# Attention weights times linear rows in three products of high and low parts

### What is the reference?

```python
B, S, H, L = (32, 256, 384, 2)
...
for l in range(L):
    m_left = jnp.einsum('bsh,oh->bso', h, W_left[l])
    m_right = jnp.einsum('bsh,oh->bso', h, W_right[l])
    u_left = jnp.einsum('bih,bjh->bij', h, m_left) / temper
    u_right = jnp.einsum('bih,bjh->bij', h, m_right) / temper
    u = u_left * adj_tri + u_left * diag_mask + u_right * jnp.swapaxes(adj_tri, 1, 2)
    delta_exp_u = jnp.exp(u) * adj
    attention = delta_exp_u / (jnp.sum(delta_exp_u, axis=2, keepdims=True) + 1e-10)
    h_lin = jnp.einsum('bsh,oh->bso', h, W_lin[l]) + b_lin[l]
    ctx = jnp.matmul(attention, h_lin)
    h = jax.nn.relu(_layer_norm(ctx, ln_a[l], ln_b[l]))
```

### Which lines change?

In step X the attention weights and the linear rows are each split in a high part (a copy to float32r by ScalarE, steps EH and HH) and a low part (a subtraction by GpSimd, steps EL and HL). TensorE then makes hi x hi, hi x lo and lo x hi for both node blocks, six float32r matmuls in place of two fp32 ones. The column of ones moves to the high part of the linear rows. All five order tables and the bank table are laid out anew with the added steps, and the scratch that the DMA descriptors may take is set to 1024.

```diff
 TENSOR_ORDER = (
-    (2, "G", 1, 2), (3, "S", 4), (2, "H", 1, 0), (3, "S", 5), (3, "P", 1), (2, "H", 1, 1), (3, "P", 2),
-    (2, "U", 1, 0), (2, "U", 1, 1), (3, "P", 3), (3, "S", 6), (3, "P", 4), (3, "S", 7), (3, "P", 5), (3, "O", 0),
-    (2, "X", 1, 0), (2, "X", 1, 1), (1, "G", 0, 0), (3, "P", 6), (1, "G", 0, 1), (1, "G", 0, 2), (1, "H", 0, 0),
-    (3, "S", 8), (1, "H", 0, 1), (2, "CT", 0), (2, "CT", 1), (1, "U", 0, 0), (3, "S", 9), (1, "U", 0, 1),
-    (2, "QK", 0), (3, "S", 10), (3, "P", 7), (3, "S", 11), (2, "QK", 1), (1, "X", 0, 0), (3, "P", 8),
-    (1, "X", 0, 1), (3, "O", 1), (3, "P", 9), (2, "V", 0), (3, "P", 10), (1, "T", 1, 0), (3, "P", 11), (2, "V", 1),
-    (1, "T", 1, 1), (3, "O", 2), (2, "S", 0), (2, "S", 1), (1, "G", 1, 0), (3, "Y", 0), (2, "S", 2), (0, "T", 0, 0),
-    (3, "Y", 1), (0, "T", 0, 1), (1, "G", 1, 1), (2, "S", 3), (2, "P", 0), (2, "QK", 2),
+    (3, "P", 3), (3, "S", 7), (1, "G", 0, 0), (2, "X", 1, 0), (2, "X", 1, 1), (1, "G", 0, 1), (3, "P", 4),
+    (1, "G", 0, 2), (3, "O", 0), (1, "H", 0, 0), (3, "S", 8), (1, "H", 0, 1), (3, "P", 5), (1, "U", 0, 0),
+    (2, "CT", 0), (3, "S", 9), (2, "CT", 1), (3, "P", 6), (1, "U", 0, 1), (3, "S", 10), (2, "QK", 0), (3, "P", 7),
+    (3, "S", 11), (2, "QK", 1), (1, "X", 0, 0), (3, "P", 8), (1, "X", 0, 1), (3, "O", 1), (2, "V", 0), (3, "P", 9),
+    (3, "P", 10), (1, "T", 1, 0), (3, "P", 11), (1, "T", 1, 1), (2, "V", 1), (3, "O", 2), (1, "G", 1, 0),
+    (2, "S", 0), (3, "Y", 0), (2, "S", 1), (3, "Y", 1), (1, "G", 1, 1), (2, "S", 2), (1, "G", 1, 2), (2, "QK", 2),
+    (2, "S", 3), (1, "H", 1, 0), (2, "P", 0), (1, "H", 1, 1), (2, "S", 4), (2, "S", 5), (1, "U", 1, 0),
+    (1, "U", 1, 1), (0, "T", 0, 0), (0, "T", 0, 1), (2, "S", 6), (2, "P", 1), (2, "P", 2),
 )
 SCALAR_ORDER = (
 ...
 GPSIMD_ORDER = (
-    (3, "ACC"), (0, "LNXp"), (2, "E", 1, 0), (2, "E", 1, 1), (2, "X", 1, 0), (2, "X", 1, 1), (2, "CLp"),
-    (1, "MASK"), (1, "E", 0, 0), (1, "E", 0, 1), (1, "X", 0, 0), (1, "X", 0, 1),
+    (2, "E", 1, 1), (2, "EL", 1, 0), (2, "EL", 1, 1), (2, "X", 1, 0), (2, "X", 1, 1), (1, "MASK"), (2, "CLp"),
+    (1, "HL", 0, 0), (1, "HL", 0, 1), (1, "E", 0, 0), (1, "E", 0, 1), (1, "EL", 0, 0), (1, "EL", 0, 1),
+    (1, "X", 0, 0), (1, "X", 0, 1), (0, "LNXp"), (2, "ACC"), (1, "HL", 1, 0), (1, "HL", 1, 1), (1, "E", 1, 0),
 )
 SYNC_ORDER = (
 ...
@@ -161,8 +163,12 @@
         hT_lo = sb("hT_lo", [P, KC, NODES], F32R)
         g_hi = sb("g_hi", [P, KC, 2 * NODES], F32R)
         g_lo = sb("g_lo", [P, KC, 2 * NODES], F32R)
-        h_lin = sb("h_lin", [P, NB, H + 2])
+        h_lin = sb("h_lin", [P, NB, H])
+        h_lin_hi = sb("h_lin_hi", [P, NB, H + 2], F32R)
+        h_lin_lo = sb("h_lin_lo", [P, NB, H], F32R)
         att = sb("att", [P, NB, 3 * P])
+        att_hi = sb("att_hi", [P, NB, NODES], F32R)
+        att_lo = sb("att_lo", [P, NB, NODES], F32R)
         z = sb("z", [P, NB, H])
         x1 = sb("x1", [P, NB, H])
         stats = sb("stats", [P, NB, 6])
@@ -230,6 +236,10 @@
         u_masked = by_layer("u_masked", NB)
         u_exp = by_layer("u_exp", NB)
         att_ready = by_layer("att_ready", NB)
+        att_hi_ready = by_layer("att_hi_ready", NB)
+        att_split = by_layer("att_split", NB)
+        lin_hi_ready = by_layer("lin_hi_ready", NB)
+        lin_split = by_layer("lin_split", NB)
         z_stats = by_layer("z_stats", 2 * NB)
         z_std = by_layer("z_std", NB)
         z_eps = by_layer("z_eps", NB)
@@ -428,6 +438,17 @@
                         pool.wait_ge(u_exp[l].sem, u_exp[l].at(g, j + 1))
                         pool.tensor_tensor(att[:, j, 0:NODES], att[:, j, 0:NODES], adj_tr[:, j, :], ALU.mult)\
                             .then_inc(att_ready[l].sem, 1)
+                    elif kind == "EL":
+                        _, l, j = step
+                        pool.wait_ge(att_hi_ready[l].sem, att_hi_ready[l].at(g, j + 1))
+                        pool.tensor_tensor(att_lo[:, j, :], att[:, j, 0:NODES],
+                                           att_hi[:, j, :].bitcast(F32), ALU.subtract).then_inc(att_split[l].sem, 1)
+                    elif kind == "HL":
+                        _, l, s = step
+                        pool.wait_ge(lin_hi_ready[l].sem, lin_hi_ready[l].at(g, s + 1))
+                        pool.tensor_tensor(h_lin_lo[:, s, :], h_lin[:, s, :],
+                                           h_lin_hi[:, s, 0:H].bitcast(F32), ALU.subtract)\
+                            .then_inc(lin_split[l].sem, 1)
                     elif kind == "X":
                         _, l, s = step
                         pool.wait_ge(z_stats[l].sem, z_stats[l].at(g, 2 * s + 2))
...
-            pool.memset(h_lin[:, :, H:H + 2], 1.0).then_inc(consts, 1)
+            pool.memset(h_lin_hi[:, :, H:H + 2].bitcast(F32), 1.0).then_inc(consts, 1)
...
@@ -478,6 +499,14 @@
                         act.wait_ge(u_masked[l].sem, u_masked[l].at(g, j + 1))
                         act.activation(att[:, j, 0:NODES], att[:, j, 0:NODES], ACT.Exp, scale=float(H) ** -0.5)\
                             .then_inc(u_exp[l].sem, 1)
+                    elif kind == "EH":
+                        _, l, j = step
+                        act.wait_ge(att_ready[l].sem, att_ready[l].at(g, j + 1))
+                        act.activation(att_hi[:, j, :], att[:, j, 0:NODES], ACT.Copy).then_inc(att_hi_ready[l].sem, 1)
+                    elif kind == "HH":
+                        _, l, s = step
+                        act.wait_ge(gnn_free[l].sem, gnn_free[l].at(g, tile_index("H", s) + 1))
+                        act.activation(h_lin_hi[:, s, 0:H], h_lin[:, s, :], ACT.Copy).then_inc(lin_hi_ready[l].sem, 1)
                     elif kind == "CT":
                         s = step[1]
 
@@ -833,13 +862,20 @@
                     elif kind == "X":
                         _, l, s = step
                         if s == 0:
-                            pe.wait_ge(gnn_free[l].sem, gnn_free[l].at(g, tile_index("H", NB)))
-                            pe.wait_ge(att_ready[l].sem, att_ready[l].at(g, NB))
-                        for j in range(NB):
-
+                            pe.wait_ge(lin_hi_ready[l].sem, lin_hi_ready[l].at(g, NB))
+                            pe.wait_ge(att_hi_ready[l].sem, att_hi_ready[l].at(g, NB))
+                        att_parts, lin_parts = (att_hi, att_lo), (h_lin_hi, h_lin_lo)
+                        terms = [(a, b, j) for a, b in ((0, 0), (0, 1), (1, 0)) for j in range(NB)]
+                        for i, (a, b, j) in enumerate(terms):
+                            if s == 0 and j == 0 and b == 1:
+                                pe.wait_ge(lin_split[l].sem, lin_split[l].at(g, NB))
+                            if s == 0 and j == 0 and a == 1:
+                                pe.wait_ge(att_split[l].sem, att_split[l].at(g, NB))
                             col = (s if j == 0 else 1 - s) * P
-                            ins = pe.matmul(tile[:, 0:H + 1], att[:, j, col:col + P], h_lin[:, j, 0:H + 1],
-                                            start=j == 0, stop=j == NB - 1)
+
+                            cols = H if b else H + 2
+                            ins = pe.matmul(tile[:, 0:cols], att_parts[a][:, j, col:col + P], lin_parts[b][:, j, 0:cols],
+                                            start=i == 0, stop=i == len(terms) - 1)
                         ins.then_inc(gnn_full[l].sem, 1)
                     elif kind == "CT":
                         s = step[1]
@@ -936,7 +972,7 @@
                                   a["L1_gnn_bv"][None], a["L1_gnn_bo"][None]]),
     }
     arrays = {k: np.ascontiguousarray(t) for k, t in arrays.items()}
-    nc = bacc.Bacc("TRN2", target_bir_lowering=False, num_devices=1)
+    nc = bacc.Bacc("TRN2", target_bir_lowering=False, num_devices=1, dynamic_dma_scratch_size=1024)
     args = [nc.dram_tensor(k, t.shape, mybir.dt.from_np(t.dtype), kind="ExternalInput").ap() for k, t in arrays.items()]
     args.append(nc.dram_tensor("out", (GRAPHS, NODES, H), F32, kind="ExternalOutput").ap())
     build(nc, *args)
```

More of the change, by code:

```diff
@@ L44 @@
 TENSOR_ORDER = (
[8 rows of a table removed]
[8 rows of a table added]
 )
 SCALAR_ORDER = (
[9 rows of a table removed]
[10 rows of a table added]
 )
 VECTOR_ORDER = (
[12 rows of a table removed]
[12 rows of a table added]
 )
 GPSIMD_ORDER = (
-    (3, "ACC"), (0, "LNXp"), (2, "E", 1, 0), (2, "E", 1, 1), (2, "X", 1, 0), (2, "X", 1, 1), (2, "CLp"),
-    (1, "MASK"), (1, "E", 0, 0), (1, "E", 0, 1), (1, "X", 0, 0), (1, "X", 0, 1),
[3 rows of a table added]
 )
 SYNC_ORDER = (
-    (0, "ldx"), (3, "stack", 2), (2, "ldres"), (1, "ldat"), (1, "ldan"), (2, "stack", 0), (2, "ldac"),
-    (2, "stack", 1), (3, "store"),
+    (0, "ldx"), (1, "ldat"), (2, "stack", 0), (2, "ldac"), (2, "stack", 1), (0, "ldan"), (3, "store"), (1, "ldres"),
+    (2, "stack", 2),
 )
 BANK = {
[8 rows of a table removed]
[8 rows of a table added]
 }
```

### What does the profiler show before the change?

The page is one execution under the profiler, slowest core; times in us unless marked ns, Lnnn a source line. Parts: engine busy times, 40 slices in busy tenths (PEclk is TensorE's granted clock), DMA queues, the critical chain, the costliest instruction groups (busy, mean ns, idle before and its releaser), DMA issues.

```text
span 1906.7 us, 46635 instructions
## 1 busy us (share of the span) xinstructions
PE 1836.7 (96%) x13568; PEld 1674.3 (88%) x13568; DVE 1621.5 (85%) x5334; ACT 1245.7 (65%) x3495; POOL 335.6 (18%) x585
## 2 busy tenths in 40 slices
PE   3799999999999999999999999999999999999976
PEld 3788999999999999998999899999999999999865
DVE  5788888988888988889888888898888898888865
ACT  1157667667666767766767766766766676776666
POOL 1121112111112211111211111211111221111110
PEclk9899999999999999999999999999999999999987
DMA  5177555567655557655557755556765555764554
GB/s 172 40 101 108 80 78 86 88 99 107 86 87 75 90 92 107 96 81 78 90 84 107 107 78 77 86 88 99 107 86 87 75 90 92 107 96 74 79 76 61
DMA packets 149892, 171.51 MB, mean 90 GB/s; under 512 B 9825, under 2 KB 137569, under 8 KB 149857
## 3 DMA queue, kind: packets, MB, share of 16 engines
q1 hardware_dynamic: 149856, 171.09, 58.4%
HBM read 57.80 MB, written 12.58 MB: 37 GB/s over the span
## 4 chain that ended last, share of the span: by engine, by line
PE 94%; DMA 2%; DVE 2%; ACT 1%; issue 1%; SPq 0%; POOL 0%; DVEq 0%; ACTq 0%; POOLq 0%
PE ps_bank L765 63%; PE ps_bank L884 9%; PE ps_bank L841 9%; PE ps_bank L896 5%; PE ps_bank L874 5%; PE ps_bank L806 2%; DMA qk_stack<-qk_parts 1%; PE ps_bank L848 1%; DMA prob_t<-in_w 1%; SPq L329 0%; ACT prob L507 0%; ACT prob L516 0%; ACT prob_t L527 0%; DVE w_lo_left L553 0%; DVE stats L581 0%
## 5 line engine op out<-in xcount | busy, mean ns | idle before, releaser
L507 ACT ACTIVATE prob<-neg_t,neg_max 128x256 f32<-128x256 f32 x768 | 382.6, 502 | 72.0 <-DVE neg_max L709 48.9
L516 ACT ACTIVATE prob<-prob,row_scale 128x256 f32<-128x256 f32 x768 | 343.8, 502 | 74.0 <-DVE row_scale L730 74.0
L709 DVE CUSTOM_DVE_ANT_0 neg_t<-ps_bank,adj_c 128x256 f32<-128x256 f32 x768 | 290.0, 417 | 66.0 <-PE ps_bank L874 63.6
L475 ACT ACTIVATE g_hi<-ps_bank 128x512 fp32r<-128x512 f32 x192 | 115.0, 599 | 266.2 <-PE ps_bank L765 266.2
L527 ACT ACTIVATE prob_t<-ps_bank 128x512 f32<-128x512 f32 x384 | 228.3, 595 | 75.5 <-PE ps_bank L884 73.3
L717 DVE TENSOR_REDUCE any_t<-neg_t 128x2 f32<-128x512 f32 x384 | 254.8, 677 | 1.2
L884 PE MATMUL ps_bank<-ident,prob 128*128 128x128 f32 x1536 | 235.7, 277 | 9.2 <-ACT prob L516 7.0
L884 PEld LDWEIGHTS ps_bank<-ident,prob 128*128 128x128 f32 x1536 | 182.8, 142 | 39.2 <-issue 27.1
L841 PE MATMUL ps_bank<-h_lin,att 128*128 128x385 f32 x512 | 187.8, 500 | 5.3 <-POOL att L429 5.3
L765 PE MATMUL ps_bank<-hT_hi,w_hi_left 128*128 128x256 f32 x576 | 176.6, 307 | 16.1 <-DVE hT_lo L574 16.1
L874 PE MATMUL ps_bank<-qk_stack 128*128 128x256 f32 x768 | 160.9, 298 | 4.1 <-DMA qk_stack<-qk_parts 4.1
(11 more groups left out here) (118 smaller groups left out, 5247.0 us busy)
## 6 DMA issues: line engine op xcount, KB each, us to landing
qk_stack<-qk_parts SPq DMA_DIRECT2D x384, 256.0 KB, 7.0
x_in<-in_x SPq DMA_DIRECT2D x32, 384.0 KB, 3.8
x<-in_x SPq DMA_DIRECT2D x32, 384.0 KB, 8.4
out<-acc SPq DMA_DIRECT2D x32, 384.0 KB, 3.9
adj_n<-in_adj SPq DMA_DIRECT2D x32, 256.0 KB, 2.9
adj_tr<-in_adj_t SPq DMA_DIRECT2D x32, 256.0 KB, 2.7
adj_c<-in_adj SPq DMA_DIRECT2D x32, 256.0 KB, 8.2
prob_t<-in_w SPq DMA_DIRECT2D x30, 192.0 KB, 2.5
```

The costliest lines, as they stand in the source:

```text
L475: act.activation(g_hi[:, c, :], banks[BANK[step]][:, :], ACT.Copy).then_inc(gnn_hi[l].sem, 1)
L507: ins = act.activation(prob[:, k % PROB_BUFS, i, :], neg_t[:, k % 2, i, :], ACT.Exp, bias=neg_max[:, col:col + 1], scale=-1.0, accum_out=r ...
L516: ins = act.activation(prob[:, k % PROB_BUFS, i, :], prob[:, k % PROB_BUFS, i, :], ACT.Copy, scale=row_scale[:, col:col + 1])
L709: ins = dve.tensor_tensor_reduce(neg_t[:, k % 2, i, :], banks[BANK[step]][:, i * NODES:(i + 1) * NODES], adj_c[:, qb, :], -2.0, BIG, ALU.a ...
```

### How fast was the old version?

| | |
|---|---|
| time, median of 3 runs | 1909.39 us (1908.49 to 1910.62) |
| the profiled execution's own time | 1908.53 us |
| its span in the trace | 1906.7 us |
| mean granted TensorE clock | 0.986 |
| PE (TensorE) busy | 1836.7 us, 96% |
| PEld (weight loads, beside PE) busy | 1674.3 us, 88% |
| DVE (VectorE) busy | 1621.5 us, 85% |
| ACT (ScalarE) busy | 1245.7 us, 65% |
| POOL (GpSimd) busy | 335.6 us, 18% |

### What happened to the run time?

Change in run time: -1.7%.

The time fell from 1908.94 us to 1875.96 us (median of 4 runs each, 1872.83 to 1877.18 after the change). The ratio is 0.9833, with a 95% interval of 0.9821 to 0.9844: 1.7% faster, beside a forecast of 1878 us. The medians differ by 33 us, and the ratio gives 32.

What follows compares the result with a forecast made beforehand. The prediction took TensorE to bound the kernel: 1909.4 us less 31 for the cheaper product, with a few us gained from switches and about as many lost in waits, gave 1878 us, range 1863 to 1899.

Steps and rivals of the forecast that it cites:

- TensorE alone sets the pace: Middle of the run: TensorE busy 110.00 of 110 us, 56.7 us a graph; only its work or a new wait moves the end.
- The product is cheaper by 0.24 us a step: Attention times linear rows: two fp32 products 1.29 us, six single-pass matmuls about 1.05; 128 steps make 31 us.
- Fewer switches between kinds of matmul may add a few us: On TensorE: fewer switches gain a few us, set against about as many lost in waits.
- The added load fits beside TensorE: Per graph, ScalarE gets 4 to 5 us of copies on 39, GpSimd 7 us of subtractions on 10, off TensorE's path.
- VectorE keeps its work: VectorE stays at 50 us of a graph, now against 55.7, with only 10% of room.
- The longer chain costs 1 to 3 us: Scores to product: a copy and a subtraction add 1.3 us; 1 to 3 us in all allowed for small waits.
- strongest way to a slower kernel: Longer chain uncovered in both layers, 2.6 us a graph against 0.96 gained: 1961 us; chance of slower overall 0.07.
- some 4 us of other steps: The new order puts some 4 us of other steps before the product of attention and linear rows.

### Why was the prediction right, and where it was not?

**TensorE alone sets the pace: right.** It has no idle time in the middle 1,500 us before and after the change. A graph went from 56.61 to 55.65 us, about 0.95 us less; the sum of the prediction was 0.96 us a graph.

**The product is cheaper by 0.24 us a step: right, and the main cause.** Two fp32 matmuls of 385 columns took 1.29 us, six float32r ones take 1.05 us. (The prediction read starts 0.17 us apart, which makes 1.02 for six, and wrote about 1.05; 0.175 is what they take.) With the new order and the splits in place, going back to the fp32 product alone took the kernel from 1875.96 to 1904.42 us, 28 us of the 33 that the change won; 31 were forecast. So TensorE's work came out as time nearly one for one.

**Fewer switches between kinds of matmul may add a few us: the order did give a few us, but not for this.** With the fp32 product, the new order takes 56.57 us a graph and the old one 56.61. A change between kinds of matmul costs nothing that can be seen: a block of four fp32 transposes and two float32r matmuls behind it take 0.79 us from start to start, the same as the 0.44 and 0.35 us that they take among their own kind. The new order without any splits was 0.9968 of before, about 6 us, and with idle splits 0.9982, about 3 us. It gets there in the first 200 us, where it has issued 1,086 matmul instructions with idle splits, and 1,117 without, in place of 1,058. Banks and scratch changed with the order, and no run parts them. The prediction had set a few us won for switches against as many lost in waits. So the two steps behind its number were off in opposite ways, 28 us in place of 31 for the product and 3 us for the order, and that it came within some 2 us of the measured time is in part luck.

**The added load fits beside TensorE: right, with one term too large.** The prediction gave ScalarE 4 to 5 us more a graph. The copies take 49.0 + 66.5 = 115.5 us by their groups, 3.6 us a graph, and the busy time of ScalarE rose by only 70.6 us, 2.2 us a graph, since instructions that follow each other overlap in the record. The price of 0.50 us was taken from a scaled copy; the plain one of the same width takes 0.405 us. GpSimd rose by 222.9 us, 7.0 us a graph, as forecast. That VectorE keeps its work was right by count and not quite by time: with the order kept, the splits alone took it from 1615.8 to 1628.0 us. No run shows what that costs in the kernel's time.

**The longer chain costs 1 to 3 us: it costs about nothing per graph in this order, and 29 us in the old one.** The prediction named the longer chain as the strongest way to a slower kernel, with 1.3 us a layer uncovered and 1961 us. In the new order with fp32 products the splits cost some 3 us in all (1904.42 against 1901.18), and none of it per graph. But the mechanism is real: with the splits put into the old order, the fp32 kernel took 1937.25 us and the one with three products 1937.52 us, against 1908 us before. The forecast size was too large there: it is 0.9 us a graph, all at layer 1, in place of 1.3 us in each of two layers. The old order had 0.09 us between the masked weights and their product in layer 1, the new one has 0.73 us behind the longer chain. The prediction argued from "some 4 us of other steps" ahead of the product, which was not a measured slack. The masked weights are done 2.03 us ahead of the product, and the chain of copy and subtraction uses 2.02 of them. The prediction had neither number, so that the chain came out covered was in part luck.

So the outcome has one cause and one condition. The cause is the cheaper product, 28 us. The condition is an order in which the splits are covered: without it the same product gains nothing. In the old order the splits delay the layer 1 product by some 0.9 us a graph with fp32 operands too, first for the high part of the attention weights (0.64 us) and then for the low part. What the cheaper product saves turns, for the larger part, into waits for the norm on VectorE behind the layer 0 product. The order, with its banks and the scratch, gives 3 to 6 us.

The margin left is small. With a third of the product taken away as well, TensorE had 45 us less to do and the time fell by 21 us, with VectorE at 90% and TensorE's weight loads waiting once a graph for its norm.

### What carries over to other kernels?

Price an exchange of matmuls by the distances from start to start in a full queue, times the number of steps; where TensorE has no idle time and the prologue is covered, it comes out almost one for one. Then look at the slack: the time from the end of each operand to its first use. A split of operands adds a copy and a subtraction to that chain. In the order with 0.09 us of slack the three products lost 29 us, in the one with 0.73 us they won 33. Read the waits of the weight loads too: half of what the old order costs with three products, 0.9 of 1.90 us a graph, showed as no idle time of TensorE. The tables of the engines hold together, so a step moved for one engine alone can cost more (2097.70 us here) than the wait that it was to remove.

### What did the runs show of the hardware beyond expectation?

Sums by group mislead at a change between kinds of matmul, while the total doesn't. In the timeline of the changed kernel, one fp32 transpose block of four is followed by a product and takes 0.35 us from start to start, and the pair of float32r matmuls behind it 0.44 us where others take 0.35:

```profile
981.84 0.60 PE L920 MATMUL ps_bank<-ident,prob 128*128 128x128 f32 x4
982.19 0.60 PE L877 MATMUL ps_bank<-h_lin_hi,att_hi 128*128 128x386 f32 x2
982.63 0.52 PE L877 MATMUL ps_bank<-h_lin_lo,att_hi 128*128 128x384 f32 x2
```

Together 0.79 us, the same as 0.44 us for four transposes followed by their own kind and 0.35 us for two matmuls. So the switch costs nothing that can be seen; only the border between the two records moves by 0.09 us.

Six float32r matmuls of 384 and 386 columns took 1.05 us, 0.175 us each, at a granted clock of 1.00, the level of 2.4 GHz. The Trainium skill, "TensorE: Matmul & The Clock Gate", section "Back-to-back issue gap", gives columns / 2.4 + 2.5 ns for the gap of an isolated matmul at full clock; as an estimate that is 162.5 ns for 384 columns. The same section says that in a stream of weight loads and matmuls wide ones come faster than that, 131 ns for 512 columns. The trace, which is such a stream, doesn't agree for float32r: it is 8% above even the slower figure, and the measurement decides.

GpSimd's added work slows some instructions of VectorE, which the sum of before and after hides. VectorE did its 5,334 instructions in 1621.5 us before and 1623.4 us after. But in the new order with fp32 products, adding the splits alone took GpSimd from 351.8 to 558.7 us and VectorE from 1615.8 to 1628.0 us. Nearly all of it is in one group, the small step row_scale, whose mean went from 164 to 210 ns. The changed kernel shows it beside a subtraction of GpSimd and without one:

```profile
1014.38 0.65 DVE L759 SCALAR_TENSOR_TENSOR row_scale<-any_t,inv_sum 128x2 f32<-128x2 f32 x1
1016.29 0.15 DVE L759 SCALAR_TENSOR_TENSOR row_scale<-any_t,inv_sum 128x2 f32<-128x2 f32 x1
```

The first one ended at 1015.03, as GpSimd's subtraction for the low part of the weights (1013.57 to 1015.01) did; the second ran while GpSimd was idle, and took 0.15 us. The Trainium skill, "GPSIMD Engine Reference", section "1. Specifications", says that GpSimd shares its SBUF interfaces with VectorE and that they contend when VectorE runs in a mode with two ports or has two SBUF inputs. The trace agrees: row_scale has two SBUF inputs, and the largest group of VectorE, neg_t (128x256), which takes one of its inputs from PSUM, had a mean of 417 ns before and 418 ns after.
